# Attention block on one core: sums behind shifted scores in two slots, gate rows later in batch 0, a mixture ahead of rows in the last batch

## The chip, the core and the metric

The kernel runs on one core of a Trainium2 chip. TensorE (PE in the profile) multiplies matrices and transposes, VectorE (DVE) reduces and combines, ScalarE (ACT) evaluates functions and copies, GpSimd (POOL) does elementwise work on SBUF alone, and SyncE (SP) issues most of the transfers. The metric is the device time of one execution in microseconds; the median of the runs counts.

## The reference

One layer over 8 batches of 1024 rows with 256 features. Six modulation rows per batch (shift, scale and gate for attention and for the feed-forward part) come from a small matrix product. Attention normalises the rows and modulates them, and projects queries, keys and values for 16 heads of 16. Row 0 attends to all rows ("global"), and rows 1 to 1023 are cut into 8 windows of 64 at a stride of 128, each of which attends to itself; rows outside the windows get nothing but the bias. A feed-forward part with weights reduced to signs times a scale follows.

```python
h = _layernorm(x, axis=-1) * (1 + ca) + sa
x = x + ga * _L0_attn_ref(h, Wq, bq, Wk, bk, Wv, bv, Wo, bo)
h = _layernorm(x, axis=-1) * (1 + cb) + sb
x = x + gb * _L0_ffn_ref(h, w1, b1, w2, b2)
...
aw = jnp.einsum('bwqhd,bwkhd->bwhqk', qw, kw) * scale
ap = jax.nn.softmax(aw, axis=-1)
ctx = jnp.einsum('bwhqk,bwkhd->bwqhd', ap, vw)
```

## The kernel before

Each engine has an instruction list of its own, written by hand, and runs it in that order; engines meet at semaphores (`wait_ge`, `then_inc`). There is no scheduler: the order of the calls in `iteration` is the order on the engine.

The program has a set-up (to about 33 us), batches 0 to 6 by `iteration(b, par)`, the last batch by `last_batch`, and 16 feed-forward units of 512 rows by `unit_iteration`. Batches 1 to 4 are a hardware loop of two batches a turn; the others are written out. Batch b also prepares batch b + 1 (transposed rows X, keys K, queries Q) and finishes batch b - 1 (the output rows W).

The window attention of one batch goes in four slots m = 0 to 3 of four heads each. For a slot:

- PE `scores(b, m)` (line 641) writes two banks of scores. It waits on `shifted` until the slot before it has left those banks.
- DVE `shift_scores(b, m)` takes the row maxima (`row_max`, line 1343) and subtracts them into `prob` (line 1349), which raises `shifted`.
- ACT `exponentials(b, m)` (line 1134) replaces `prob` by its exponential.
- DVE `invert_sums(b, m)` adds the rows up (`row_sum`, line 1358) and takes reciprocals (`row_inv`, line 1362). The inverses of two slots are spread by POOL (`inv_wide`) and needed from the second and fourth slot on.
- PE `turn_probs` (line 655) transposes the probabilities, ACT copies them (`prob_t`), and PE `mix` (line 672) multiplies them with the values.

Other names in the prediction: PE `project_v` writes V0 and V1 (lines 581 to 583) and ACT `take_values` copies them into `v_diag` (line 1110). ACT `modulate` (lines 1073, 1074) writes `h_hi` and `h_full`, and POOL `low_h` (line 1894) their difference `h_lo`. DVE `statistics` ends with two small operations on SBUF tiles alone, `neg_mean` (line 1383) and `var_eps` (line 1385), and is followed by `gate_out` (`attn_tmp`, line 1429). The global row goes DVE `global_max` (`g_max`), PE `global_hop` (line 713), DVE `global_top` (`g_top`, line 1443), PE `global_hop_back` (line 718), DVE `global_shift` (`g_shift`), ACT `global_exp`, PE `global_turn` (line 725), DVE `take_turn` (`g_prob_t`), PE `global_mix` (line 733), DVE `take_mix`. DVE makes the gate rows in the set-up (`gate_rows`, lines 1849 to 1854) and raises `gates_ready`. SP stores them, loads them back for batch 0, and behind that, in its list, loads the first half of the rows of batch 2 into `x_pair`:

```python
sp.wait_ge(gates_ready, 1)
sp.dma_start(gates, gate_rows[:]).then_inc(gates_stored, 16)
sp.dma_start(g_x_again[:], x[:, 0, :]).then_inc(g_again_loaded, 16)
sp.wait_ge(gates_stored, 16)
load_gate(0, 0)
sp.dma_start(g_gate[:], gates[:, 0:E]).then_inc(g_again_loaded, 16)
sp.wait_ge(xn_ready[0], 2)
load_x_ln(2, 0)
```

DVE reads those rows in `statistics(2, 0)`, in batch 0, ahead of `invert_sums(0, 1)` and `shift_scores(0, 2)`. In batch 6 `first_unit_statistics` (line 1589) stands in place of statistics and waits for a load of the first feed-forward rows. `window_out` (line 691) writes the output rows W0 and W1 into banks that ACT must have left, and POOL `add_rest` (line 1908) and `add_win_bias` (line 1916) add biases to whole rows (`x_rest`, `x_win`).

Of the kernel before, what the change touches and what calls it, by code (L numbers as in the profile page):

```python
# [28 lines left out]
DVE_BEFORE, DVE_FIRST, DVE_STEPS = 22, 9, 12  # L29
# [134 lines left out]
def adaln_block(nc, x, wq, bq, wk, bk, wv, bv, wo, bo, w1, w1t, b1, w2t, b2, ct, wmod, wkt, ident_in, hmask_in, out):  # L164
# [3 lines left out]
    with ExitStack() as ctx, ExitStack() as early:  # L168
# [265 lines left out]
        last, last_par = NB - 1, (NB - 1) % 2  # L434
# [140 lines left out]
        def _(pe):  # L575
# [139 lines left out]
            def global_hop_back(b):  # L715

                pe.wait_ge(small_free, small_use(b, HOP))
                nc.tensor.matmul(small[:, P:P + 1], g_top[:], ones[0:1, 0:1], start=True, stop=True).then_inc(small_full, 1)
# [137 lines left out]
            def iteration(b, par):  # L856
# [5 lines left out]
                if isinstance(b, int) and b == 0:  # L862
                    global_hop(0)
                project_v(b, 1)
                if isinstance(b, int) and b == 0:
                    global_hop_back(0)
# [4 lines left out]

                if isinstance(b, int) and b == 0:

                    pe.wait_ge(gates_ready, 1)
                turn_probs(b, 0)
                turn_x(b + 1, 1 - par, 0, 0)
                turn_x(b + 1, 1 - par, 0, 1)
                global_turn(b)
                scores(b, 2)
# [24 lines left out]
            def last_batch():  # L904
# [11 lines left out]
                turn_first_unit(1)  # L916
                window_out(last - 1, 1 - last_par, 0)
                global_mix(last, last_par)
# [133 lines left out]
            gate_products()  # L1052
            batches(pe, iteration)
# [4 lines left out]
        def _(act):  # L1058
# [132 lines left out]
            def iteration(b, par):  # L1191
# [12 lines left out]
                copy_turned(b, 0)  # L1204
                modulate(b + 1, 1 - par, 0, 0)
                modulate(b + 1, 1 - par, 0, 1)
                if isinstance(b, int) and b == last - 2:
                    act.wait_ge(w_loaded, 16 * 5)
                    nc.scalar.activation(ffn.w2_sign, w2t_raw, ACT.Sign).then_inc(signs_ready, 1)
# [114 lines left out]
        def _(dve):  # L1324
# [274 lines left out]
            def iteration(b, par):  # L1599
# [4 lines left out]
                global_shift(b)  # L1604
                if prev:
                    shift_scores(b, 0)
# [3 lines left out]
                if prev:  # L1610
                    invert_sums(b, 0)

                    shift_scores(b, 1)
                    take_context(b - 1, 1 - par, 1)
# [10 lines left out]
                take_mix(b)  # L1625
                if not after:
                    first_unit_statistics()
                invert_sums(b, 2)

                shift_scores(b, 3)  # L1630
# [212 lines left out]
            shift_scores(0, 1)  # L1843
            dve.wait_ge(mod_rest_full, 1)
# [11 lines left out]
            global_top(0)  # L1856
            statistics(1, 1)
            invert_sums(0, 0)
# [223 lines left out]
```

## Time and profile before

| what | us |
|---|---|
| median of 3 runs | 536.75 (536.6 to 540.14) |
| profiled execution, its own time | 536.82 |
| span of the profiled execution | 535.0 |
| PE busy | 512.6 (96%) |
| DVE busy | 434.6 (81%) |
| ACT busy | 374.0 (70%) |
| POOL busy | 292.3 (55%) |

The span runs from the first to the last instruction. A busy PE is not a PE at its peak, since matmuls overlap. A row of the timeline has start, duration, engine, line, operation, output and inputs, the count where equal neighbours were merged, and in brackets the idle time of the engine just before it with what ended it. Rows of PE and DVE may overlap by some hundredths, because an operation drains while the next starts.

### The profile page before, as it was taken

The page shows a single profiled execution, that of the slowest core. Times are in us where ns is not written, and L with a number is a line of the kernel's source. Part 1 is how long each engine was busy: PE and PEld are TensorE (multiplying, and loading weights), DVE is VectorE, ACT ScalarE, POOL GpSimd, SP SyncE. Part 2 cuts the span into 40 slices and gives each one's busy share as a digit, 9 for nine tenths or more (in the row PEclk, how much of TensorE's full clock was granted, in tenths as well). Part 3 has the DMA queues.
Part 4 walks back from the last instruction along what each step waited for, and adds up shares of the span by engine and source line. Part 5 has one row for each costly group of instructions (what it writes and reads, how often), then busy time and mean ns, then how long its engine had stood idle before and what let it go on. Part 6 is the DMA issues. An engine that isn't in the chain of part 4 may idle for free.

```text
span 535.0 us, 14207 instructions
## 1 busy us (share of the span) xinstructions
PE 512.6 (96%) x5156; PEld 437.0 (82%) x5156; DVE 434.6 (81%) x1052; ACT 374.0 (70%) x594; POOL 292.3 (55%) x270
## 2 busy tenths in 40 slices
PE   8998999998999999999999999999999999999997
PEld 7775877877787877868777899898999989999996
DVE  5887998988888988888887878887888888878762
ACT  2547786868688696878777677666767766676750
POOL 4116356271826436371648667655766765576643
PEclk8998999999999999999999999999999999999999
DMA  8727660815345180452521222212122212212112
GB/s 211 211 56 191 183 168 6 217 30 163 88 112 136 41 206 3 113 136 75 114 75 56 89 88 91 66 65 89 58 79 88 88 57 70 88 61 79 39 41 81
DMA packets 52209, 52.32 MB, mean 98 GB/s; under 512 B 3608, under 2 KB 51376, under 8 KB 52152
## 3 DMA queue, kind: packets, MB, share of 16 engines
q1 hardware_dynamic: 48808, 48.22, 32.1%
q10 hardware_dynamic: 3344, 3.31, 2.2%
q8 instruction: 39, 0.64, 0.5%
q14 instruction: 18, 0.15, 0.1%
HBM read 34.72 MB, written 16.79 MB: 96 GB/s over the span
## 4 chain that ended last, share of the span: by engine, by line
PE 61%; DVE 14%; issue 7%; ACT 5%; POOL 5%; DMA 4%; SPq 2%; ACTq 0%; POOLq 0%; DVEq 0%
PE bank L961 19%; PE bank L989 18%; PE bank L691 4%; PE bank L641 4%; DVE row_max L1343 3%; DVE row_sum L1358 3%; DVE prob L1349 3%; PE bank L940 2%; PE bank L655 2%; PE bank L581 2%; PE bank L583 2%; PE bank L582 2%; ACT v_diag L1110 2%; ACT prob L1134 2%; DMA x_pair<-in_x 2%
## 5 line engine op out<-in xcount | busy, mean ns | idle before, releaser
L989 PE MATMUL bank<-signs,act_hi 128*128 128x256 f32 x512 | 120.6, 278 | 0.7 <-DVE act_lo L1738 0.4
L1282 ACT ACTIVATE bank<-bank,ffn_small 128x512 f32<-128x512 f32 x128 | 95.4, 754 | 36.9 <-PE bank L961 36.9
L989 PE MATMUL bank<-signs,act_lo 128*128 128x256 f32 x512 | 120.2, 277 | 0.0
L1738 DVE TENSOR_TENSOR act_lo<-bank,act_hi 128x512 fp32r<-128x512 f32 x128 | 86.8, 689 | 26.2 <-ACT bank L1282 24.1
L989 PEld LDWEIGHTS bank<-signs,act_hi 128*128 128x128 f32 x512 | 96.3, 188 | 3.9 <-DVE act_lo L1738 1.3
L989 PEld LDWEIGHTS bank<-signs,act_lo 128*128 128x128 f32 x512 | 96.2, 188 | 2.5
L1280 ACT ACTIVATE act_hi<-bank,ffn_small 128x512 fp32r<-128x512 f32 x68 | 53.3, 784 | 34.1 <-PE bank L961 34.1
L2012 POOL TENSOR_TENSOR y<-y,y_tmp 128x256 f32<-128x256 f32 x64 | 47.4, 741 | 31.1 <-DVE y_tmp L1757 30.6
L1736 DVE CAST act_hi<-bank 128x512 fp32r<-128x512 f32 x60 | 41.0, 684 | 21.1 <-ACT bank L1282 21.1
L1358 DVE TENSOR_REDUCE row_sum<-prob 128x16 f32<-128x1024 f32 x32 | 38.9, 1214 | 18.6 <-ACT prob L1134 18.4
L961 PE MATMUL bank<-h_hi,signs 128*128 128x512 f32 x128 | 52.6, 411 | 0.0
L1999 POOL TENSOR_TENSOR y<-x_pair,out_bias 128x1024 f32<-128x1024 f32 x16 | 38.5, 2405 | 25.3 <-DMA out<-y 25.1
L961 PE MATMUL bank<-f_h_hi,signs 128*128 128x512 f32 x128 | 51.6, 403 | 0.0
L961 PE MATMUL bank<-h_lo,signs 128*128 128x512 f32 x128 | 50.3, 393 | 0.0
L961 PE MATMUL bank<-f_h_lo,signs 128*128 128x512 f32 x128 | 50.2, 392 | 0.0
L1894 POOL TENSOR_TENSOR h_lo<-h_full,h_hi 128x512 fp32r<-128x512 f32 x14 | 17.9, 1276 | 57.9 <-ACT h_full L1074 57.5
L1170 ACT COPY prob_t<-bank 128x512 f32<-128x512 f32 x64 | 34.4, 593 | 14.8 <-PE bank L655 14.8
L1349 DVE TENSOR_TENSOR prob<-bank,row_max 128x512 f32<-128x512 f32 x64 | 41.2, 686 | 2.7
L1343 DVE TENSOR_REDUCE row_max<-bank 128x8 f32<-128x512 f32 x64 | 39.8, 663 | 3.1 <-PE bank L641 3.0
L641 PE MATMUL bank<-k_split,q_full 32*64 32x128 f32 x1024 | 35.3, 274 | 7.2 <-DVE prob L1349 7.1
L641 PEld LDWEIGHTS bank<-k_split,q_full 32*64 32x64 f32 x1024 | 27.8, 131 | 15.0 <-issue 8.9
L1870 POOL TENSOR_TENSOR rstd<-var_eps,neg_half 128x4 f32<-128x4 f32 x16 | 16.4, 1022 | 43.1 <-DVE var_eps L1385 43.1
(200 smaller groups left out, 1252.6 us busy)
## 6 DMA issues: line engine op xcount, KB each, us to landing
x_pair<-x_between SPq DMA_DIRECT2D x16, 512.0 KB, 3.9
out<-y SPq DMA_DIRECT2D x15, 512.0 KB, 2.9
x_pair<-in_x SPq DMA_DIRECT2D x24, 256.0 KB, 4.0
x_win<-in_x SPq DMA_DIRECT2D x16, 256.0 KB, 4.0
x_between<-x_win SPq DMA_DIRECT2D x16, 256.0 KB
x_rest<-in_x SPq DMA_DIRECT2D x8, 256.0 KB
x_between<-x_rest SPq DMA_DIRECT2D x8, 256.0 KB
f_gate_now<-gates_between SPq DMA_DIRECT2D x16, 128.0 KB, 3.8
```

The lines of the kernel that those rows point to most:

```text
L641: done = nc.tensor.matmul(score[j2][64 * par:64 * par + 64, p * P:(p + 1) * P], q_full[rows, c, tok], k_split[rows, c, :, tok], start=True ...
L961: done = nc.tensor.matmul(hidden[f % 4][:], w1_sign[:, e, f * P:(f + 1) * P], h[par][:, e, :], start=e == 0 and h is f_hi, stop=e == EC - ...
L989: done = nc.tensor.matmul(result[t % 2][:, 0:E], a[par][:, f, t * P:(t + 1) * P], w2_sign[:, f, :], start=f == 0 and a is act_hi, stop=f = ...
L1280: nc.scalar.activation(act_hi[par][:, f, :], bank, ACT.Gelu, scale=alpha1[:, f:f + 1], bias=bias1[:, f:f + 1])
L1282: nc.scalar.activation(bank, bank, ACT.Gelu, scale=alpha1[:, f:f + 1], bias=bias1[:, f:f + 1]).then_inc(gelu_done, 1)
L1343: done = nc.vector.reduce_max(row_max[:, j2, :], rows[j2], AX)
L1349: done = nc.vector.tensor_tensor(prob[:, m % 2, j2 * 512:(j2 + 1) * 512].rearrange("q (s k) -> q s k", k=WIN), rows[j2], row_max[:, j2, :] ...
L1358: nc.vector.reduce_sum(row_sum[:, c, m % 2, :], prob[:, m % 2, :].rearrange("q (s k) -> q s k", k=WIN), AX).then_inc(dve_step, 1)
L1736: nc.vector.tensor_copy(act_hi[par][:, f, :], bank).then_inc(f_step, 1)
L1738: nc.vector.tensor_tensor(act_lo[par][:, f, :], bank, act_hi[par][:, f, :].bitcast(F32), ALU.subtract).then_inc(act_lo_ready, 1)
L1999: nc.gpsimd.tensor_tensor(y[:, par, :, :], x_in[:, par, :, :], out_bias[:].unsqueeze(1).broadcast_to([P, TT, E]), ALU.add).then_inc(y_star ...
L2012: nc.gpsimd.tensor_tensor(y[:, par, t, :], y[:, par, t, :], y_tmp[:, t % 2, :], ALU.add).then_inc(y_ready, 1)
```

## The change

Four edits, all of them of order alone; no instruction is added or taken away.

- DVE in batches 1 to 6: `shift_scores(b, 1)` stands ahead of `invert_sums(b, 0)`, and in batches 0 to 6 `shift_scores(b, 3)` ahead of `invert_sums(b, 2)`. In batch 6 it also stands ahead of `first_unit_statistics`.
- Set-up and batch 0: DVE does `global_top(0)` and `statistics(1, 1)` ahead of the gate rows, then `global_shift(0)`, and `invert_sums(0, 0)` moves into the batch. PE does `global_hop(0)` ahead of both halves of the values and `global_hop_back(0)` between them, and in batch 0 turns the rows and does `scores(0, 2)` ahead of `global_turn(0)` and `turn_probs(0, 0)`. ACT copies the turned probabilities behind the first two modulations.
- Last batch: PE does `global_mix` ahead of `window_out(last - 1, ..., 0)`.
- Two constants of the step counter of DVE follow the moves.

```diff
-DVE_BEFORE, DVE_FIRST, DVE_STEPS = 22, 9, 12
+DVE_BEFORE, DVE_FIRST, DVE_STEPS = 21, 10, 12
...
                 project_v(b, 0)
                 if isinstance(b, int) and b == 0:
-                    global_hop(0)
+                    global_hop_back(0)
                 project_v(b, 1)
-                if isinstance(b, int) and b == 0:
-                    global_hop_back(0)
...
-                if isinstance(b, int) and b == 0:
-
-                    pe.wait_ge(gates_ready, 1)
-                turn_probs(b, 0)
+                if prev:
+                    turn_probs(b, 0)
                 turn_x(b + 1, 1 - par, 0, 0)
                 turn_x(b + 1, 1 - par, 0, 1)
-                global_turn(b)
+                if prev:
+                    global_turn(b)
                 scores(b, 2)
+                if isinstance(b, int) and b == 0:
+                    global_turn(0)
+
+                    pe.wait_ge(gates_ready, 1)
+                    turn_probs(0, 0)
...
+                global_mix(last, last_par)
                 window_out(last - 1, 1 - last_par, 0)
-                global_mix(last, last_par)
...
-                global_shift(b)
                 if prev:
+                    global_shift(b)
                     shift_scores(b, 0)
...
                 if prev:
-                    invert_sums(b, 0)
-
                     shift_scores(b, 1)
+                invert_sums(b, 0)
+                if prev:
                     take_context(b - 1, 1 - par, 1)
                 take_turn(b, par)
...
                 take_mix(b)
+                shift_scores(b, 3)
                 if not after:
                     first_unit_statistics()
                 invert_sums(b, 2)
 
-                shift_scores(b, 3)
                 take_context(b, par, 0)
...
             shift_scores(0, 1)
+            global_top(0)
+            statistics(1, 1)
             dve.wait_ge(mod_rest_full, 1)
...
                                            ALU.mult).then_inc(gates_ready, 1)
-            global_top(0)
-            statistics(1, 1)
-            invert_sums(0, 0)
+            global_shift(0)
```

DVE at the end of the set-up and at the start of batch 0. Before:

```order
L1349 TENSOR_TENSOR prob<-bank,row_max 128x512 x2
L1845 COPY modt<-bank 128x16
L1846 TENSOR_SCALAR modt<-bank 128x16
L1849 TENSOR_SCALAR gate_sign<-bank 8x512
L1850 TENSOR_SCALAR gate_rows<-bank 8x512
L1852 SCALAR_TENSOR_TENSOR gate_rows<-gate_rows,bank 8x512
L1854 SCALAR_TENSOR_TENSOR gate_rows<-gate_sign,gate_rows 8x512
L1443 TENSOR_REDUCE g_top<-bank 1x128
L1374 BN_STATS stats<-x_pair 128x6 x4
L1377 MEMSET var_eps 128x4
L1379 BN_AGGR mean_var<-stats 128x2 x4
L1385 TENSOR_TENSOR var_eps<-var_eps,mean_var 128x4
```

The same engine and place after the change (its lines are counted in the changed file):

```order
L1355 TENSOR_TENSOR prob<-bank,row_max 128x512 x2
L1449 TENSOR_REDUCE g_top<-bank 1x128
L1380 BN_STATS stats<-x_pair 128x6 x4
L1383 MEMSET var_eps 128x4
L1385 BN_AGGR mean_var<-stats 128x2 x4
L1391 TENSOR_TENSOR var_eps<-var_eps,mean_var 128x4
L1853 COPY modt<-bank 128x16
L1854 TENSOR_SCALAR modt<-bank 128x16
L1857 TENSOR_SCALAR gate_sign<-bank 8x512
L1858 TENSOR_SCALAR gate_rows<-bank 8x512
L1860 SCALAR_TENSOR_TENSOR gate_rows<-gate_rows,bank 8x512
L1862 SCALAR_TENSOR_TENSOR gate_rows<-gate_sign,gate_rows 8x512
```

The five operations of `global_top(0)` and `statistics(1, 1)` have moved from behind the gate rows to ahead of them.

DVE in the loop over batches, from the keys of the next batch to the context of the batch before (REGISTER_ALU and ISA rows are the loop's own arithmetic and waits). Before:

```order
L1407 COPY key_now<-keys 128x64
L1358 TENSOR_REDUCE row_sum<-prob 128x16
L1360 REGISTER_ALU
L1362 RECIPROCAL row_inv<-row_sum 128x2x4x2
L1343 TENSOR_REDUCE row_max<-bank 128x8 x2
L1345 REGISTER_ALU
L1347 ISA
L1349 TENSOR_TENSOR prob<-bank,row_max 128x512 x2
```

After:

```order
L1413 COPY key_now<-keys 128x64
L1349 TENSOR_REDUCE row_max<-bank 128x8 x2
L1351 REGISTER_ALU
L1353 ISA
L1355 TENSOR_TENSOR prob<-bank,row_max 128x512 x2
L1364 TENSOR_REDUCE row_sum<-prob 128x16
L1366 REGISTER_ALU
L1368 RECIPROCAL row_inv<-row_sum 128x2x4x2
```

The sums of slot 0 have gone behind the shift of slot 1; what stands on either side is the same.

PE in the last batch, from the transposed global scores on. Before:

```order
L725 MATMUL bank<-ident,g_score 128x128 x2
L641 MATMUL bank<-k_split,q_full 64x128 x16
L845 MATMUL bank<-ident,h_full 128x128 x8
L691 MATMUL bank<-w_o,ctx_full 128x256 x4
L733 MATMUL bank<-x_n,g_prob_t 32x256 x8
```

After:

```order
L725 MATMUL bank<-ident,g_score 128x128 x2
L641 MATMUL bank<-k_split,q_full 64x128 x16
L845 MATMUL bank<-ident,h_full 128x128 x8
L733 MATMUL bank<-x_n,g_prob_t 32x256 x8
L691 MATMUL bank<-w_o,ctx_full 128x256 x4
```

The mixture (line 733) has changed places with the output rows (line 691).

## Rows read from the trace of the kernel before

**Rows 1.** Windows, batch 4: stretch, length, busy PE, PEld, DVE, ACT, POOL, PEclk, DMA, GB/s.
```profile
152.00:182.30 30.30, 29.27 (x420) 23.49 (x419) 26.10 (x64) 23.59 (x43) 15.48 (x13) 1.00 0.41 110
```

**Rows 2.** Timeline of PE, batch 4: scores of slots 2 and 3.
```profile
162.96 1.10 PE L641 MATMUL bank<-k_split,q_full 32*64 32x128 f32 x32 [0.55 <-DVE prob L1349]
...
171.22 1.10 PE L641 MATMUL bank<-k_split,q_full 32*64 32x128 f32 x32 [0.48 <-DVE prob L1349]
```

**Rows 3.** Timeline of DVE, batch 4: sums of slot 0, shift of slot 1.
```profile
158.75 1.22 DVE L1358 TENSOR_REDUCE row_sum<-prob 128x16 f32<-128x1024 f32 x1 [0.78 <-ACT prob L1134]
...
160.18 1.22 DVE L1343 TENSOR_REDUCE row_max<-bank 128x8 f32<-128x512 f32 x2
...
162.73 0.68 DVE L1418 TENSOR_TENSOR ctx_full<-bank,inv_t 128x512 f32<-128x512 f32 x1
```

**Rows 4.** Timelines of ACT, POOL and DVE, batch 4, from the values on.
```profile
156.14 1.50 ACT L1110 COPY v_diag<-bank 64x256 f32<-64x256 f32 x4 [0.80 <-PE bank L583]
...
163.89 2.62 POOL L1894 TENSOR_TENSOR h_lo<-h_full,h_hi 128x512 fp32r<-128x512 f32 x2 [8.88 <-ACT h_full L1074]
...
165.57 0.95 DVE L1383 TENSOR_TENSOR neg_mean<-mean_var,neg_one 128x4 f32<-128x4 f32 x1
...
169.87 1.29 DVE L1349 TENSOR_TENSOR prob<-bank,row_max 128x512 f32<-128x512 f32 x2
```

**Rows 5.** Instructions of line 1383, whole trace: ns shortest/median/longest, first and last start.
```profile
L1383 DVE TENSOR_TENSOR neg_mean<-mean_var,neg_one x8: 161/942/1049, 7.6 to 195.7; 128x4 f32<-128x4 f32 x8
```

**Rows 6.** The chain that ended last, batch 0: start, us, what.
```profile
36.31 0.69 DVE gate_rows L1854
...
39.94 4.21 DMA x_pair<-in_x
...
50.75 1.10 PE bank L641 x32
```

**Rows 7.** Timeline of DVE, end of the set-up and batch 0.
```profile
36.91 0.67 DVE L1443 TENSOR_REDUCE g_top<-bank 1x128 f32<-1x512 f32 x1
37.52 1.38 DVE L1374 BATCH_NORM_STATS2 stats<-x_pair 128x6 f32<-128x256 f32 x4
...
39.43 1.22 DVE L1358 TENSOR_REDUCE row_sum<-prob 128x16 f32<-128x1024 f32 x1
...
46.03 0.71 DVE L1383 TENSOR_TENSOR neg_mean<-mean_var,neg_one 128x4 f32<-128x4 f32 x1
```

**Rows 8.** Windows of batch 0, columns as in Rows 1: the granted clock.
```profile
42.00:46.00 4.00, 3.02 (x49) 1.99 (x52) 2.64 (x15) 4.00 (x7) 1.83 (x2) 0.77 0.83 202
46.00:50.00 4.00, 4.00 (x30) 2.88 (x23) 3.90 (x7) 2.72 (x5) 3.62 (x5) 0.80 0.94 242
```

**Rows 9.** Loads of x_pair (line 441), 39 to 47 us: from issue to landing.
```profile
DMA to landing us min/median/max: 3.8/4.0/4.2
```

**Rows 10.** DMA issues of 39 to 52 us: KB, us from issue to landing.
```profile
raw<-in_w2t ACTq DMA_DIRECT2D x1, 1024.0 KB, 8.1
```

**Rows 11.** Timelines of DVE, POOL and PE, batch 6, around the fourth slot.
```profile
234.43 1.41 DVE L1589 BATCH_NORM_STATS2 stats<-x_pair 128x6 f32<-128x256 f32 x4 [1.84 <-DMA x_pair<-x_between]
...
236.84 2.39 POOL L1908 TENSOR_TENSOR x_rest<-x_rest,gated_bias 128x1024 f32<-128x1024 f32 x1
...
241.00 1.10 PE L641 MATMUL bank<-k_split,q_full 32*64 32x128 f32 x32 [0.98 <-DVE prob L1349]
...
241.37 0.41 DVE L1437 TENSOR_REDUCE g_max<-g_score 128x1 f32<-128x256 f32 x1
```

**Rows 12.** Timelines of PE, POOL and DVE, last batch.
```profile
257.20 2.00 PE L691 MATMUL bank<-w_o,ctx_full 128*128 128x256 f32 x8 [1.29 <-ACT h_full L1161]
259.13 1.07 PE L733 MATMUL bank<-x_n,g_prob_t 128*32 128x256 f32 x16
...
265.73 2.35 POOL L1908 TENSOR_TENSOR x_rest<-x_rest,gated_bias 128x1024 f32<-128x1024 f32 x1
...
268.75 0.16 DVE L1713 TENSOR_TENSOR var_eps<-var_eps,mean_var 128x4 f32<-128x4 f32 x1
```

More of the change, by code:

```diff
@@ L1052, in _ @@
             gate_products()
+            global_hop(0)
             batches(pe, iteration)
@@ L1202, in iteration @@
                     take_inverse(b - 1, 1)
-                copy_turned(b, 0)
+                if prev:
+                    copy_turned(b, 0)
                 modulate(b + 1, 1 - par, 0, 0)
                 modulate(b + 1, 1 - par, 0, 1)
+                if not prev:
+                    copy_turned(b, 0)
                 if isinstance(b, int) and b == last - 2:
@@ L1610, in iteration @@
                 if prev:
-                    invert_sums(b, 0)
                     shift_scores(b, 1)
+                invert_sums(b, 0)
+                if prev:
                     take_context(b - 1, 1 - par, 1)
```

## Prediction

> **What bounds the kernel now.** I read the page's shares first: PE is busy for 96% of the span, so only a stretch in which PE waits can pay. The second half, the feed-forward units, has next to no such stretch and isn't edited. So I went through the attention part batch by batch, with the windows, the timelines of PE, DVE, ACT and POOL, and the chain.
>
> In a steady batch the reader is to see that PE waits only twice. The window of batch 4 has 29.27 us of PE in 30.30 [rows 1], and the missing 1.03 us are the two waits for `prob`, 0.55 us ahead of `scores(4, 2)` and 0.48 us ahead of `scores(4, 3)` [rows 2]. From there to the values of the next batch PE never waits. So a batch can gain 1.03 us at most, six batches 6.2 us, and the question is what these waits hang on.
>
> The first hangs on DVE's order. DVE stood idle for 0.78 us until the exponentials of slot 0 came, added them up from 158.75 to 160.18, and only then shifted slot 1, to 162.73 [rows 3]. The second wait hangs on something else. ACT starts the values at 156.14, released by PE, and is then busy without a break through the modulations that release POOL. POOL's two `h_lo` run from 163.89 to 166.51. DVE's `neg_mean` starts at 165.57 and lasts 0.95 us, to 166.52, so it ends 0.01 us behind `h_lo` [rows 4]. That is a few elements per lane; the shortest of its kind took 0.161 us, the median 0.942 [rows 5]. The long ones are those of batches 0 to 5, where `h_lo` runs. So DVE is held by POOL there. Behind the hold DVE works without a break through `gate_out`, `invert_sums(4, 1)` and `shift_scores(4, 2)`, to 171.16 [rows 4], and `scores(4, 3)` starts at 171.22.
>
> This closes a loop: values on PE, then ACT, then POOL, then the held DVE, then `scores(b, 3)`, then PE without a wait to the next values. It has no slack, and it sets the period.
>
> **Slots two and four in batches 1 to 6.** DVE now shifts slot 1 in the time in which it waited, and adds slot 0 afterwards. The work between the keys and `neg_mean` is the same, so DVE comes to `neg_mean` earlier by 0.78 us at most, at 164.79 instead of 165.57, which is inside `h_lo` still [rows 3, 4]. Nothing that ACT does ahead of `h_lo` is edited. So the hold ends when it ended before, and `scores(b, 3)` starts when it did. PE gains 0.55 us ahead of `scores(b, 2)` and waits 1.03 instead of 0.48 us ahead of `scores(b, 3)`. Price per batch: 0; bounds: nothing lost, since no engine is asked for anything later, and 1.03 us gained, if the hold were gone and PE's own work came last. In batch 5 a sign operation of ACT, and in batch 6 `mean_w1`, stand in the same gap, with the same end.
>
> In the fourth slot `shift_scores(b, 3)` moves ahead of sums that waited for ACT. PE comes to `scores(b + 1, 0)` behind a long run of its own in batches 1 to 5 and isn't waiting there: both its waits are named above [rows 1, 2]. Price 0. Who is asked later is `invert_sums(b, 2)`, whose reciprocals POOL needs with slot 3 only.
>
> **Set-up and batch 0.** Here the edit moves work onto the path. The chain runs from the gate rows, done at 37.00 (36.31 + 0.69), over SP's store, reload and the load of batch 2's rows, landed at 44.15 (39.94 + 4.21), to `statistics(2, 0)`, `invert_sums(0, 1)`, `shift_scores(0, 2)` and `scores(0, 3)` at 50.75 [rows 6]. That load is queued on SP behind `gates_ready`. The change puts `global_top(0)` and `statistics(1, 1)` ahead of the gate rows. Their prices: from 36.91 to 37.52, 0.61 us, and from 37.52 to 39.43, 1.91 us [rows 7]. So `gates_ready` is 2.52 us later, and the load lands at 46.67. Behind it DVE gets back what `neg_mean` lost to `h_lo` in this batch, 0.71 less 0.16, so 0.55 us [rows 5, 7], because `h_lo` now comes earlier: `invert_sums(0, 0)` has left the way ahead of `pick_modulation(1)`. Late by 2.52 - 0.55 = **2.0 us** at `scores(0, 3)`; bounds 1.4, if PE's other work ahead of it comes early enough to save some, and 2.5, if the hold stays. What the other moves of batch 0 gain (the hop ahead of the values, `scores(0, 2)` ahead of the turned probabilities) lies on PE and ACT before that landing and is covered by it: price 0. Behind `scores(0, 3)` PE works on without a wait to K1 of the next batch, and then ACT without one to the first exponentials of batch 1, so the delay isn't caught up.
>
> PE then stands idle longer in front of `scores(0, 3)`. Before, the granted clock was 0.77 and 0.80 in two stretches of 4 us, which is nearly half of the time at the lower of the two levels (1.2 against 2.4 GHz), and PE had been busy for only 3.02 of the 4 us in which it fell; that is 4 x 0.23 + 4 x 0.20 = 1.7 us of PE work lost [rows 8], then still beside the wait for the load. If such a stretch now falls behind `scores(0, 3)`, where nothing covers it, it costs up to 1.7 us, if it falls into the wait nothing. I take the middle, **0.8 us**.
>
> The load now runs beside a transfer of 1 MB that ACT issues in this batch (w2t). The loads of rows of that time landed 3.8 to 4.2 us after their issue, and the last of them ran beside the 1 MB one, which took 8.1 us itself [rows 9, 10]. I take 0 for it. The Trainium skill ("DMA: Bandwidth & Descriptors", section "Queues, rings and completion order") says that a DMA engine takes turns between the queues that have work for it, packet by packet, so that a load from SP and one from ACT would share evenly. By that rule my estimate is that 512 KB, which take 2.6 us at the 202 GB/s of this stretch [rows 8], take twice that, and the sum would be 2.6 us higher. The landing times above do not show it.
>
> **Batch 6.** `scores(7, 0)` waited 0.98 us for `prob`, since DVE waited for a load ahead of slot 3's shift (1.84 us, to 234.43) [rows 11]. With the shift moved ahead, PE goes on earlier. But next in PE's list is the hop, which needs `g_max`, and `g_max` stands behind the first unit's statistics and `invert_sums(6, 2)`. The statistics now start at least 0.7 us later (a shift of 2.55 us, from 160.18 to 162.73 [rows 3], in place of a wait of 1.84), so that their `neg_mean` meets `x_rest` on POOL (236.84 to 239.23) and is held to its end. So `g_max` ends at about 241.7, as before (241.78) [rows 11], and the hop starts there instead of at 242.10. Gain **0.3 us**; bounds 0 and 0.98.
>
> **Last batch.** PE waited 1.29 us for a bank and then did the output rows and, from 259.13, the mixture (1.07 us) [rows 12]. If the mixture's input is there, it now fits into the wait, and PE is 1.0 us earlier behind it. DVE's last shift follows PE, but then `var_eps` (two SBUF inputs, like `neg_mean`) would come at 267.75 and meet `x_rest` on POOL, which ends at 268.08. From 268.75 to about 268.10 it gains **0.65 us** [rows 12]. DVE, then POOL's `inv_wide`, then PE carry that into the first unit. Bounds 0.3 and 1.0.
>
> **The sum.** 536.82 (profiled execution) + 2.0 + 0.8 - 0.3 - 0.65 = 538.7. The median of the runs is 0.07 us below the profiled execution, so **538.6 us**, 0.3% above the kernel before. A measurement of this kernel can tell about 1%, 5.4 us, from no change; this is no change. Its own range is 536.2 (1.4 + 0 - 0.98 - 1.0) to 541.0 (2.5 + 1.7 and no gain).
>
> **Rivals.**
>
> *The hold gives way.* If DVE, earlier, slips past POOL, then `scores(b, 3)` is bound by PE alone, and a batch saves up to 1.03 us, six 6.2: 538.6 - 6.2 = 532.4. For it: both waits of PE name DVE. Against it: DVE would have to be ahead of `h_lo`'s start, 1.7 us earlier than before, and has 0.78 to win. Chance 0.10.
>
> *The late gate rows are covered.* If the load of batch 2's rows isn't what `statistics(2, 0)` waits for, the 2.0 and 0.8 us fall away: 536.75 - 0.95 = 535.8. For it: ACT and PE come earlier in batch 0. Against it: the chain goes through that load without a gap. Chance 0.15.
>
> *The load is stuck behind the 1 MB transfer* (slower). The load is issued 2.5 us later now, and ACT's modulations, which stand ahead of the transfer in ACT's list, aren't later, so that the two meet. If the transfer is served as one piece ahead of it, the load lands as late as that transfer did, 8.1 instead of 4.0 us from its issue [rows 9, 10], 4.1 us later: 542.7. It decides from the point at which the transfer is issued ahead of the load. Against it: the loads that landed in 4.2 us at most. Chance 0.09.
>
> **How the numbers follow.** The forecast keeps 0.66. The range leaves out the first and the third rival (0.19) and takes in the second with its ends and the bounds of the forecast: 534.8 to 541.2. Faster by over 1% (below 531.4) needs the hold to give way and batch 0 to cost nothing: 0.05. Slower by over 1% (above 542.1) is most of the third rival: 0.07. Within 1%: 0.88.
>
> **What the changed kernel's profile would show.** In steady batches PE's wait ahead of `scores(b, 2)` is gone and the one ahead of `scores(b, 3)` is about 1 us, with `neg_mean` still ending with `h_lo` and the same period. `gates_ready` comes at about 39.5, `statistics(2, 0)` starts at about 46.7 behind the load, and `scores(0, 3)` at about 52.7. In batch 6 PE waits for `g_max`; in the last batch the mixture lies ahead of the output rows. I am wrong if the period falls below 30 us, if another load than that of batch 2 is last in batch 0, or if the half clock falls on more than one batch.

## The result, and the profile after

The changed kernel takes 545.53 us (median of 13 runs, 541.61 to 548.97); the kernel before, run beside it, 538.83 us (13 runs, 536.6 to 544.94). The ratio is 1.0118 with a 95% interval of 1.0094 to 1.0142: slower by 1.2%, outside the range of the forecast. The profiled execution took 542.35 us with a span of 540.5 us, against 536.82 and 535.0; so the two traces hold 5.5 of the 6.7 us between the medians.

Where these 5.5 us arise is read from when PE starts the same operation in both traces:

| PE starts | before, us | after, us | later by |
|---|---|---|---|
| scores(0, 0), in the set-up | 20.36 | 20.66 | 0.30 |
| scores(0, 3) | 50.75 | 56.41 | 5.66 |
| scores(1, 0) | 58.39 | 66.29 | 7.90 |
| scores(6, 0) | 209.84 | 217.54 | 7.70 |
| scores(7, 0) | 241.00 | 247.62 | 6.62 |
| scores(7, 1) | 249.86 | 256.55 | 6.69 |
| the turning of the last inverses (line 853) | 276.19 | 281.73 | 5.54 |
| (end of the span) | 535.0 | 540.5 | 5.5 |

Batch 0 alone costs 7.6 us (7.90 - 0.30), batches 1 to 5 nothing, and batch 6 and the last batch give back some 1.1 us each.

The chain that ended last, after, batch 0 (start, us, what), which answers to [rows 6]:

```profile
39.12 0.69 DVE gate_rows L1862
...
42.76 7.60 DMA x_pair<-in_x
...
50.39 1.41 DVE stats L1380 x4
...
55.07 1.30 DVE prob L1355 x2
...
56.41 1.98 PE bank L641 x32
```

It is the same chain as before. The gate rows end at 39.81, 2.51 us later once the 0.30 us of the set-up are taken off. But the load takes 7.60 us from its issue instead of 4.21 [rows 6]. It goes out in two pieces of 256 KB, and this is the second; the first took 4.2 us (3.8 before). The issues of the two pieces by SP and of the 1 MB transfer of weights by ACT, after:

```profile
42.08 0.64 SPq L441 DMA_DIRECT2D x_pair<-in_x  x1
42.76 0.62 SPq L441 DMA_DIRECT2D x_pair<-in_x  x1
42.85 0.42 ACTq L1192 DMA_DIRECT2D raw<-in_w2t  x1
```

The transfer's issue begins 0.09 us behind that of the second piece and ends 0.11 us ahead of it (43.27 against 43.38). The DMA issues of 30 to 60 us, after (KB, us to landing; the transfer took 8.1 us before [rows 10]), and the two queues between 45 and 48 us, a window each (packets, MB, share of 16 engines; q1 carries what SP issues, q10 what ACT issues):

```profile
raw<-in_w2t ACTq DMA_DIRECT2D x1, 1024.0 KB, 9.5
...
x_pair<-in_x SPq DMA_DIRECT2D x3, 256.0 KB, 5.9
...
q10 hardware_dynamic: 192, 0.20, 93.2%
q1 hardware_dynamic: 31, 0.03, 9.9%
...
q10 hardware_dynamic: 232, 0.24, 87.8%
q1 hardware_dynamic: 61, 0.06, 25.4%
...
q10 hardware_dynamic: 114, 0.12, 60.9%
q1 hardware_dynamic: 102, 0.10, 51.9%
```

The load and the transfer of weights run at the same time, and the transfer moves most of the packets, 192 to 31 in the first of these three microseconds and 114 to 102 in the last. Windows, after (columns as in [rows 1], of which [rows 8] shows batch 0 before), and the timeline of PE:

```profile
50.00:54.00 4.00, 0.00 (x0) 0.00 (x0) 3.50 (x14) 0.06 (x1) 1.23 (x3) 0.65 0.57 134
54.00:58.00 4.00, 2.67 (x36) 2.30 (x36) 2.65 (x5) 1.54 (x2) 3.92 (x4) 0.50 0.13 20
58.00:62.00 4.00, 4.00 (x30) 2.27 (x22) 3.50 (x5) 0.69 (x1) 3.17 (x2) 0.57 0.74 242
```

```profile
55.18 1.08 PE L682 MATMUL bank<-ident,inv_wide 128*128 128x128 f32 x4 [6.61 <-POOL inv_wide L1891]
...
171.57 1.99 PE L691 MATMUL bank<-w_o,ctx_full 128*128 128x256 f32 x8 [0.41 <-ACT h_full L1077]
...
178.92 1.10 PE L641 MATMUL bank<-k_split,q_full 32*64 32x128 f32 x32 [0.59 <-DVE prob L1355]
```

PE is idle for 6.61 us and then works at the lower of the clock's two levels (granted clock 0.50, which is 1.2 of 2.4 GHz), where it is on the path: from scores(0, 3) to scores(1, 0) it needs 9.88 us instead of 7.64. In the steady batch 4 its waits [rows 2] now stand ahead of the output rows (0.41) and of `scores(4, 3)` (0.59), 1.00 us in all against 1.03, and the period is 30.25 us. Timelines of POOL and DVE, after, batches 4 and 6, which answer to [rows 4, 11]:

```profile
171.59 2.61 POOL L1900 TENSOR_TENSOR h_lo<-h_full,h_hi 128x512 fp32r<-128x512 f32 x2 [8.87 <-ACT h_full L1077]
...
173.27 0.95 DVE L1389 TENSOR_TENSOR neg_mean<-mean_var,neg_one 128x4 f32<-128x4 f32 x1
...
243.81 2.39 POOL L1914 TENSOR_TENSOR x_rest<-x_rest,gated_bias 128x1024 f32<-128x1024 f32 x1
...
245.53 0.69 DVE L1602 TENSOR_TENSOR neg_mean<-mean_var,neg_one 128x4 f32<-128x4 f32 x1
```

`neg_mean` still ends with `h_lo` (174.22 and 174.20), and in batch 6 with `x_rest` (246.22 and 246.20).

### The profile page after: what moved, and what is told of

Its sections match the earlier page's. It is cut to its first block, busy times and chain, and to the rows that moved or that the text cites. A ratio compares the mean times of both kernels' runs of the same rounds, so it can differ in the third digit from the quotient of the medians.

```text
span 540.5 us, 14207 instructions
## 1 busy us (share of the span) xinstructions
PE 515.8 (95%) x5156; PEld 439.1 (81%) x5156; DVE 435.8 (81%) x1052; ACT 373.6 (69%) x594; POOL 291.9 (54%) x270
## 4 chain that ended last, share of the span: by engine, by line
PE 64%; DVE 10%; ACT 9%; issue 8%; POOL 4%; DMA 3%; SPq 0%; ACTq 0%; POOLq 0%; DVEq 0%
PE bank L963 18%; PE bank L991 18%; PE bank L691 4%; PE bank L641 3%; PE bank L581 3%; PE bank L655 3%; PE bank L583 3%; PE bank L582 3%; ACT v_diag L1113 3%; PE bank L942 2%; DVE row_max L1349 2%; DMA x_pair<-in_x 2%; DVE prob L1355 2%; DVE row_sum L1364 2%; PE bank L672 2%
```

## The experiments

The theory from these two traces: the loss lies in batch 0 and has three parts, late gate rows (2.0 us), the load beside the 1 MB transfer (3.4) and PE's lower clock behind the wait (2.2); in steady batches the hold of DVE sets the period. Its rivals: the new order of PE and ACT in batch 0 costs, or the slots do. All runs were timed beside the kernel before, whose median lay between 538.44 and 539.95 us in these rounds; the ratio is to the median of the same round. The last three columns are from the traces: how far PE's scores(0, 3) stands behind scores(0, 0), scores(1, 0) behind scores(0, 3), and the period of batch 4 (scores(5, 0) behind scores(4, 0)).

| kernel | median, us | ratio (95% interval) | to (0, 3) | to (1, 0) | period |
|---|---|---|---|---|---|
| before (profile) | 538.83 | 1 | 30.39 | 7.64 | 30.26 |
| changed | 545.53 | 1.0118 (1.0094 to 1.0142) | 35.75 | 9.88 | 30.25 |
| no_batch0 | 537.91 | 0.9963 (0.9934 to 0.9993) | 30.39 | 7.64 | 30.24 |
| gates_only | 545.84 | 1.0099 (1.0064 to 1.0134) | 36.48 | 10.01 | 30.26 |
| gates_first | 539.36 | 1.0023 (0.9999 to 1.0046) | 31.24 | 7.63 | 30.26 |
| load_early | 536.13 | 0.9934 (0.9905 to 0.9964) | 29.42 | 7.64 | 30.25 |
| no_batch0_early | 537.64 | 0.9967 (0.9945 to 0.9988) | 30.00 | 7.64 | 30.27 |
| w2t_later | 543.01 | 1.0056 (1.0025 to 1.0086) | 32.65 | 10.43 | 30.25 |
| fill | 542.20 | 1.0062 (1.0040 to 1.0085) | 37.40 | 7.63 | 30.26 |
| w2t_fill | 544.14 | 1.0079 (1.0051 to 1.0108) | 33.64 | 7.65 | 30.25 |
| w2t_fill_short | 538.54 | 0.9994 (0.9972 to 1.0017) | 32.41 | 7.64 | 30.26 |
| reduce_before | 538.11 | 0.9972 (0.9951 to 0.9992) | 31.04 | 7.77 | 29.86 |
| reduce_stats | 534.88 | 0.9911 (0.9882 to 0.9941) | 29.42 | 7.63 | 29.72 |
| best | 533.95 | 0.9892 (0.9864 to 0.9921) | 29.41 | 7.63 | 29.70 |

### Which edit costs: no_batch0, gates_only, gates_first

**no_batch0** takes the slots and the last batch alone: of the diff shown above, the hunks of DVE's `iteration` that move `shift_scores(b, 1)` and `shift_scores(b, 3)`, and the exchange of `global_mix` and `window_out`.

> The kernel before with the shifts of the second and fourth slot ahead of the sums and the mixture ahead of the last rows, but set-up and batch 0 as before. Theory (the whole loss lies in batch 0, through the late gate rows): scores(1, 0) starts as before, at 58.4 us; batch 6 and the last batch gain the 1.1 us each that the changed kernel's trace shows there; span 532.8, 0.996 of the time before. Rival (the new order of the slots costs something that shows only in timed runs): 1.000 or above.

scores(1, 0) stands 38.03 us behind scores(0, 0), as before, and the ratio is 0.9963: these edits gain about 2 us by the medians (0.4 to 3.6 by the interval) and 1.5 us in the traces (span 533.5 against 535.0). In this run the hop of batch 6 waited 0.53 us for `g_max`, and scores(7, 1) gained 0.5 us, not the 1.1 us expected of batch 6.

**gates_only** is the kernel before with one exchange in DVE's set-up:

```diff
             shift_scores(0, 1)
+            global_top(0)
+            statistics(1, 1)
             dve.wait_ge(mod_rest_full, 1)
...
                                            ALU.mult).then_inc(gates_ready, 1)
-            global_top(0)
-            statistics(1, 1)
             invert_sums(0, 0)
```

> The kernel before, with global_top(0) and statistics(1, 1) of DVE ahead of the gate rows and nothing else changed. Theory (late gate rows alone make the loss): the load of batch 2's rows is issued 2.5 us later and lands near 50, scores(0, 3) starts near 56, scores(1, 0) near 66; span 541 to 543, 1.010 to 1.016 of the kernel before. Rival (the moves of PE and ACT in batch 0 make the loss): span below 537, 1.000 to 1.004.

One exchange makes the loss: scores(0, 3) comes 6.1 us later (36.48 against 30.39), with a load of 7.13 us (its second piece), and PE then runs at the lower clock (10.01 against 7.64).

**gates_first** is the changed kernel with this exchange taken back, the rest of batch 0 as changed.

> The changed kernel with DVE's gate rows back ahead of global_top(0) and statistics(1, 1), and everything else as changed, the moves of PE and ACT in batch 0 too. Theory (of the batch 0 edits only this one exchange costs): the load lands near 44.2 us, neg_mean is no longer held since h_lo comes earlier, scores(0, 3) starts 29.8 to 30.4 us and scores(1, 0) 37.4 to 38.0 us behind scores(0, 0) (30.39 and 38.03 before); 0.993 to 0.997 of the kernel before. Rival (the moves of PE and ACT cost too): scores(1, 0) 40 us or more behind scores(0, 0) and 1.000 or above.

Neither: scores(1, 0) stands 38.87 us behind scores(0, 0), 0.84 more than before, where 37.4 to 38.0 and 40 were expected. The timeline of PE in this run shows why:

```profile
37.93 0.38 PE L718 MATMUL bank<-ones,g_top 1*128 1x1 f32 x2 [2.43 <-DVE g_top L1449]
```

With `global_hop_back(0)` ahead of the second half of the values, PE waits for `g_top`, which stands behind the gate rows again; the values come late, and at the lower clock (0.51 from 40 to 42 us). The two halves of the edit belong together: the hop back ahead of V1 needs `g_top` early, and an early `g_top` makes the gate rows late. The cost of the late gate rows must be taken away elsewhere.

### What makes the load slow: load_early, no_batch0_early, w2t_later

**load_early** moves two lines of SP in the changed kernel:

```diff
             load_rows(0, 0)
+            sp.wait_ge(xn_ready[0], 2)
+            load_x_ln(2, 0)
             sp.wait_ge(gates_ready, 1)
...
             sp.dma_start(g_gate[:], gates[:, 0:E]).then_inc(g_again_loaded, 16)
-            sp.wait_ge(xn_ready[0], 2)
-            load_x_ln(2, 0)
```

> The changed kernel, with the load of batch 2's rows ahead of the wait for the gate rows in SP's list. Theory (that load's place behind the gate rows is the whole cost of the batch 0 edits): statistics(2, 0) starts behind the turned global scores, near 43 us, without waiting; scores(0, 3) starts at 49.5 to 50.5; span 531.5 to 533, 0.990 to 0.995 of the kernel before. Rival (the new order of PE and ACT in batch 0 costs as well): span 535 or more.

Timeline of DVE in this run, with no wait in front:

```profile
42.94 1.40 DVE L1380 BATCH_NORM_STATS2 stats<-x_pair 128x6 f32<-128x256 f32 x4
```

`gate_rows` is as late as in the changed kernel, and yet batch 0 is 1.0 us shorter than before (29.42 + 7.64 against 38.03). So the late gate rows cost time through this load alone. **no_batch0_early** has the early load with the old order of batch 0.

> The kernel before with the edits of the slots and of the last batch and with the early load of batch 2's rows, set-up and batch 0 else as before. Theory (in the old order of batch 0 neg_mean is held until h_lo ends at 46.7, wherever the load is; the moves of batch 0 are worth about 1 us once the load is out of the way): scores(0, 3) starts at 50.7, scores(1, 0) at 58.4, span 532.5 to 533.5, 0.993 to 0.996 of the kernel before. Rival (the early load does it all): scores(0, 3) at 49.8 and the time of the changed kernel with the early load.

It lies between: scores(0, 3) at 30.00, a gain of 0.4 by the load alone, where none was expected; the other 0.6 us of load_early are the moves of PE, ACT and DVE in batch 0. In the changed kernel they were hidden behind the load. The time missed what was expected: the ratio of 0.9967 is not told apart from the 0.9963 of no_batch0, so in the old order of batch 0 the early load shows in the trace and not in the medians.

**w2t_later** is the changed kernel with ACT issuing the 1 MB transfer a slot later:

```diff
                 exponentials(b, 1)
-                if load:
-                    load_ffn_weights(1)
...
                 if load:
+                    load_ffn_weights(1)
                     load_ffn_weights(2)
```

> The changed kernel, with the first 1 MB transfer of weights issued by ACT one slot later, behind the exponentials of slot 2 and beside the second such transfer. Theory (the load of batch 2's rows was slow because it ran beside this transfer): that load lands 4 to 4.4 us from its issue instead of 7.6, scores(0, 3) starts near 53 instead of 56.4, and the span is 537.2 with the same clock loss or 535 with none; 0.990 to 0.994 of the changed kernel, 1.000 to 1.005 of the kernel before. Rival (the load is slow by itself when it starts so late, whatever runs beside it): 7.6 us and a span of 540.5.

The load alone is fast again. The chain of this run, and its DMA issues of 30 to 66 us:

```profile
44.16 4.51 DMA x_pair<-in_x
```

```profile
raw<-in_w2t ACTq DMA_DIRECT2D x1, 1024.0 KB, 5.8
...
x_pair<-in_x SPq DMA_DIRECT2D x3, 256.0 KB, 4.3
```

The load's two pieces, with the traces put in order by how far the issue of a piece ends ahead of the transfer's (below 0: behind it; start plus length of the issues in the timelines of SP and ACT), show what decides:

| kernel | piece | its issue ends ahead of the transfer's by, us | lands, us from its issue |
|---|---|---|---|
| w2t_later | second | 10.31 | 4.51 |
| before | second | 2.45 | 4.21 |
| no_batch0 | second | 2.45 | 4.67 |
| gates_only | first | 0.61 | 4.2 |
| changed | first | 0.55 | 4.2 |
| gates_only | second | -0.06 | 7.13 |
| changed | second | -0.11 | 7.60 |
| fill | first | -0.33 | 7.5 |
| fill | second | -0.98 | 9.24 |

Every piece of this load that went out ahead of the transfer, in the other traces too, landed 3.5 to 4.7 us from its issue, and every piece that went out behind it took 7.1 us or more. Between 0.06 us behind and 0.55 us ahead no run lies. The time was 1.0056, a little above the expected 1.005, since the clock loss stayed and even grew: 10.43 us from scores(0, 3) to scores(1, 0), 2.79 more than before. PE's wait in this run, and a window behind it:

```profile
53.48 0.63 PE L682 MATMUL bank<-ident,inv_wide 128*128 128x128 f32 x4 [3.51 <-POOL inv_wide L1890]
```

```profile
54.00:58.00 4.00, 3.39 (x36) 2.74 (x36) 2.23 (x5) 1.61 (x2) 3.92 (x4) 0.50 0.51 139
```

So with a fast load, too, the wait that the late gate rows leave is followed by the lower clock.

### The clock, and whether the parts add up: fill, w2t_fill, w2t_fill_short

**fill** gives PE work in its wait:

```diff
                 project(b + 1, "K0", WK, 0)
+                if isinstance(b, int) and b == 0:
+                    keep_running(40)
                 turn_inverse(b, 0)
                 scores(b, 3)
```

> The changed kernel, with 40 multiplications of ones by ones on PE in batch 0, ahead of its wait for the spread inverses, into a bank that the mix behind it overwrites; they add work and no result. Theory (2.2 us of the loss are PE at the lower clock behind its idle 6.6 us): the granted clock stays at 1.00 or near it from 54 to 62 us, scores(1, 0) starts 7.6 to 7.7 us after scores(0, 3) instead of 9.9, span 538.3, 0.994 to 0.997 of the changed kernel. Rival (the stretch of low clock only moves, or the stretch is long for another reason): 9.9 us, span 540.5.

Windows of this run:

```profile
54.00:58.00 4.00, 4.00 (x39) 4.00 (x38) 3.85 (x14) 0.00 (x0) 2.29 (x4) 1.00 0.00 0
58.00:62.00 4.00, 3.90 (x54) 2.95 (x53) 3.07 (x6) 1.54 (x2) 3.92 (x4) 1.00 0.29 72
```

The clock stays at 1.00 and the stretch takes 7.63 us: the 2.2 us are the clock's. The profiled span of 541.7 us doesn't show the gain, since in that execution the set-up took 1.3 us more and the load 1.65 (9.24 us from its issue), and another 1.4 us lie behind scores(7, 0); the medians do, 1.0062 / 1.0118 = 0.9945. Not all of that is the clock: at the loop's second turn, in batch 3, PE stands still in the other traces for about 1 us that the chain calls "issue" (no wait that the profile shows), and this stall is missing here, which is 0.9 us (scores(3, 0) to scores(4, 0) 30.26 us against 31.17).

**w2t_fill** has both edits, with `keep_running(24)`; **w2t_fill_short** with `keep_running(14)`.

> The changed kernel with both: the first 1 MB transfer one slot later, and 24 multiplications of ones by ones ahead of PE's wait in batch 0 (added work without a result). Theory (late gate rows, the transfer beside the load and the lower clock are three separate costs that add up): what is left of batch 0's loss is the late gate rows alone, 2.0 to 2.5 us; scores(0, 3) starts 33.0 us and scores(1, 0) 40.6 to 40.8 us behind scores(0, 0) (30.39 and 38.03 before); with the gains of batch 6 and the last batch the time is that of the kernel before, 0.998 to 1.002. Rival (the three are not separate: one of the edits only helps where the other is missing): 1.004 or above, as with either alone.

This one missed by its time, 1.0079, and by 0.5 us in batch 0 (41.29 us to scores(1, 0)). The filling outlasted the wait by 1.06 us. And in batch 3, behind the usual stall (1.05 us), PE stood still a second time and then ran at the lower clock, 4.1 us in all (scores(3, 0) to scores(4, 0) 35.46 us against 31.34). The chain of this run:

```profile
131.08 2.85 issue
```

> The run with both edits again, with 14 multiplications of ones instead of 24: the longer filling outlasted the wait by 1.06 us (it ended at 56.88 us, DVE's shift at 56.30), and PE stood 2.85 us at the loop's second turn for its own instructions, which nothing in batch 0 explains. Theory (three separate costs): scores(0, 3) starts 32.5 to 32.8 us and scores(1, 0) 40.1 to 40.5 us behind scores(0, 0), so 2.1 to 2.5 us of batch 0's loss are left; the time is 0.998 to 1.002 of the kernel before if the stall for instructions is gone, 1.006 if it stays. Rival (not separate): scores(1, 0) 42 us or more behind scores(0, 0).

With the shorter filling the second stall is down to 0.72 us, scores(0, 3) stands 32.41 and scores(1, 0) 40.05 us behind scores(0, 0), and the time is 0.9994. What is left of batch 0's loss is 2.02 us, the forecast's 2.0 for the late gate rows. So the parts of the 7.6 us are 2.0, 3.4 (7.60 - 4.21) and 2.2 (9.88 - 7.64), and they add up. They aren't quite separate: w2t_later takes 3.1 us off the load (7.60 - 4.51), but its clock costs 0.55 us more (10.43 - 9.88), so only 2.55 of the 7.6 us are gone.

### The hold in steady batches: reduce_before, reduce_stats, best

**reduce_stats** is load_early with the two small operations of DVE's statistics written as reductions, with a constant column beside the variance, and `neg_mean` of the first feed-forward unit in the same way:

```diff
-        self.all_mean_var = sb("mean_var", [P, 8, 2])
+        self.all_mean_var = sb("mean_var", [P, 8, 3])
...
-                nc.vector.memset(var_eps[:, 4 * half:4 * half + 4], EPS)
+                nc.vector.memset(mean_var[:, 4 * half:4 * half + 4, 2:3], EPS)
...
-                    nc.vector.tensor_tensor(neg_mean[:], mean_var[:, 0:4, 0], neg_one[:], ALU.mult)
+                    nc.vector.reduce_sum(neg_mean[:], mean_var[:, 0:4, 0:1], AX, negate=True)
...
-                nc.vector.tensor_tensor(part, part, mean_var[:, 4 * half:4 * half + 4, 1],
-                                        ALU.add).then_inc(stats_ready, 1)
+                nc.vector.reduce_sum(part, mean_var[:, 4 * half:4 * half + 4, 1:3],
+                                     AX).then_inc(stats_ready, 1)
```

> The changed kernel with the early load, and with neg_mean and var_eps made by DVE reductions with one operand in SBUF (a negated sum over one element; a sum of the variance and a constant beside it) instead of operations with two. Theory (DVE is held by POOL's h_lo through its second SBUF operand, and this hold sets the start of scores(b, 3)): neg_mean takes under 0.3 us while h_lo runs, the wait of 0.59 us ahead of scores(b, 3) is gone, the period of a batch falls from 30.25 to 29.6 or 29.7, the span is about 530.3, 0.985 to 0.989 of the kernel before. Rival (another operation of DVE is then held, or DVE's own queue sets the period): period 30.25 and 0.993.

Timelines of POOL, DVE and PE in this run, batch 4:

```profile
162.04 2.62 POOL L1900 TENSOR_TENSOR h_lo<-h_full,h_hi 128x512 fp32r<-128x512 f32 x2 [8.87 <-ACT h_full L1077]
...
163.68 0.16 DVE L1389 TENSOR_REDUCE neg_mean<-mean_var 128x4 f32<-128x4 f32 x1
...
162.02 1.99 PE L691 MATMUL bank<-w_o,ctx_full 128*128 128x256 f32 x8 [0.42 <-ACT h_full L1077]
```

`neg_mean` takes 0.16 us in the middle of `h_lo`, PE's wait ahead of `scores(4, 3)` is gone, and the period falls by 0.53 us. The hold was real, it came from the form of the operation, and it set the period. What remains is PE's 0.42 us for ACT. Batches 1 and 2 gain 0.45 and 0.50 us, but batch 5 nothing (30.97 us against 30.99): there ACT turns weights into signs for 1.95 us, and DVE waits 1.34 us for the exponentials. The time missed what was expected, 0.9911 instead of 0.985 to 0.989, for this reason and for one in batch 6, below. **reduce_before** makes the same edit in the kernel before.

> The kernel before with neg_mean and var_eps made by reductions with one operand in SBUF, order unchanged. Theory (without the hold the old order waits only for its own first wait): the wait of 0.48 us ahead of scores(b, 3) is gone, the one of 0.55 ahead of scores(b, 2) stays, the period falls from 30.26 to 29.75 or 29.8, span about 532, 0.993 to 0.996 of the kernel before; beside the run with the new order it shows that the new order of the slots pays once the hold is gone. Rival (the hold isn't what sets the period): 30.26 and 1.000.

The period is 29.86, 0.40 less, and its wait ahead of `scores(b, 2)` stays at 0.56: without the hold the new order of the slots is worth 0.14 us a batch (29.86 - 29.72). The time gained less than expected (0.9972 instead of 0.993 to 0.996). In the traced execution PE ran at the lower clock in more of batch 0 (0.50 from 46 to 50 us; 31.04 us to scores(0, 3) against 30.39); whether this is so in the other executions wasn't shown.

In batch 6 of reduce_stats the hold sat on another operation, and PE waited 1.11 us for `g_max` behind it. Its line there, and the same line in **best**, where it is a reduction too (ns shortest, median, longest):

```diff
-                nc.vector.tensor_scalar_add(first.var_eps, first.mean_var[:, :, 1], EPS).then_inc(first.stats_ready, 1)
+                nc.vector.reduce_sum(first.var_eps, first.mean_var[:, :, 1:3], AX).then_inc(first.stats_ready, 1)
```

```profile
L1603 DVE TENSOR_SCALAR var_eps<-mean_var x1: 1883/1883/1883, 235.5 to 235.5; 128x4 f32<-128x4 f32 x1
```

```profile
L1603 DVE TENSOR_REDUCE var_eps<-mean_var x1: 151/151/151, 236.0 to 236.0; 128x4 f32<-128x8 f32 x1
```

> The changed kernel with the early load and all statistics of the attention part by reductions with one operand in SBUF, those of the first feed-forward unit in batch 6 too. In the run before, var_eps of that unit, an operation of a scalar on SBUF, was held for 1.88 us until POOL's addition ended, and PE waited 1.11 us for g_max behind it. Theory (the hold is tied to the form of the operation, not to the one that comes first): var_eps takes under 0.3 us, the wait for g_max is gone or under 0.3, the time is 0.8 to 1.1 us less than with the tensor-scalar form, 0.989 to 0.990 of the kernel before. Rival (the operation behind it is held instead): wait of 1.1 us and 0.991.

This wait of PE is gone, and **best** takes 533.95 us, 0.9892 (0.9864 to 0.9921) of the kernel before: faster than the kernel before and the changed one.

## Why the prediction was wrong, step by step

**What bounds a steady batch**: right. The period didn't change (30.25), `neg_mean` ended with `h_lo`, and reduce_stats shows that the hold set the period. Two details were off. DVE's wait shrank by 0.12 us, not up to 0.78, since it then waited 0.66 us for PE's scores of slot 1, and `neg_mean` came only 0.02 us sooner in the batch. And the price if the hold were gone, 1.03 us a batch, is 0.53 in batch 4 and nothing in batch 5: the rival with 532.4 us was too generous, because PE next waits for ACT.

**Late gate rows**: right. They came 2.51 us later, `neg_mean` gave back 0.55, and the 2.0 us stand by themselves in w2t_fill_short.

**The load beside the transfer of 1 MB**: this is the step that failed. The prediction said "I take 0 for it"; it cost 3.4 us. The reason given, that the last load of before "ran beside the 1 MB one" [rows 9, 10], was a wrong reading of the trace: that load had landed at 44.15, and up to then the transfer, issued at 42.61, had moved no packet. What two queues do beside each other stood elsewhere in the trace of before. These are the queues from 45 to 48 us, when the second half of the rows, issued by SP from 42.26 on, ran beside the transfer:

```profile
q10 hardware_dynamic: 702, 0.72, 92.8%
q1 hardware_dynamic: 135, 0.14, 17.8%
```

And the two issues were bound to meet: 2.5 us later than 39.94 is 42.5, and the transfer went out at 42.61. The rival "stuck behind the 1 MB transfer" had the meeting, its place, nearly its size (4.1 us) and the point that decides, "from the point at which the transfer is issued ahead of the load": by the ends of the issues the table above shows just that step. Its chance of 0.09 rested on the same loads of 4.2 us at most, and the range left it out. The Trainium skill ("DMA: Bandwidth & Descriptors", "Queues, rings and completion order") has the queues served in turn, which gave an estimate of 2.6 us: the right sign, and nearer than the 0. Here the share wasn't even: between 45 and 48 us q10 moved 538 packets (192 + 232 + 114) and q1 194 (31 + 61 + 102). What makes it uneven, and whether the share alone makes the landing late, wasn't shown.

**The clock**: the mechanism was right and the size off, 2.24 us against 0.8 with a bound of 1.7. The bound came from a stretch in which PE was idle for 1 of 4 us and ran at the lower level for less than half of the time [rows 8]; behind the wait of the changed kernel the granted clock was 0.50 in one stretch of 4 us and 0.57 in the next. The slow load isn't needed for it: w2t_later, with a load of 4.51 us and 3.51 us of idle PE, lost 2.79 us. So this term was too small by itself.

**The other moves of batch 0, price 0**: right while the load was last. With the load out of the way they are worth 0.6 us.

**Batch 6**: 1.0 us against 0.3, with bounds of 0 and 0.98. The hold by `x_rest` is there, but `x_rest` itself ended 0.73 us earlier against PE than before, because POOL didn't wait for the gate row's load (0.83 us before); so `g_max` was in time. In no_batch0, where POOL waited 0.75 us, the hop waited for `g_max` and the gain was 0.5, near the forecast. How much of the 1.0 us is the edit's stays open: scores(6, 0) to scores(7, 1) takes 40.02 us before and 39.01 after, but 39.14 in gates_only, which has the old order there and where DVE waited 1.18 us for its load instead of 1.84, and 38.96 to 40.00 in the other traces with the new order and the old form of the statistics.

**Last batch**: 1.15 us against 0.65, bounds 0.3 and 1.0. The mixture now runs ahead of the output rows, at 262.74, as forecast, and `var_eps` took 0.16 us: it came when `x_rest` was ending (274.28 against 274.33) and wasn't held.

**The sum**: forecast +1.85 us (2.0 + 0.8 - 0.3 - 0.65); the traces give 5.36 + 2.24 - 0.2 - 1.0 - 1.15 and 0.3 of the set-up, 5.5. The other 1.2 us between the medians lie in runs without a trace; that the landing of the load changes from run to run is likely and wasn't shown. Without the 3.4 us of the load the traces give 2.1 us, near the forecast, but that is luck in part: the clock cost 1.4 us more than forecast, and batch 6 and the last batch gave back 1.2 us more.

## What to carry to other kernels

When an edit delays a transfer, ask of every other queue what it issues at the new time, not only how long the transfer took at the old one; a landing time is evidence for its own neighbours alone. A load that doesn't depend on a semaphore shouldn't stand behind it in a queue's list: here moving two lines took the changed kernel from 1.0118 to 0.9934 of the time before, though in the old order of batch 0, where the load wasn't late, it showed nothing in the medians. And waits of 3.5 and 6.6 us on TensorE cost twice in this kernel, once as the wait and once as the clock behind it (2.8 and 2.2 us).

An engine that is held by another shows as a tiny operation with a long duration. Its form can be changed without changing what it computes: a reduction over a column beside it took 0.16 us where the operation with two operands took 0.95.

## What the runs showed of the hardware that was not expected

- Two DMA queues in use at once were not served evenly: 2.8 packets of the 1 MB transfer to one of SP's loads (538 to 194) over 3 us in the changed kernel, 5.2 (702 to 135) in the kernel before. A piece of 256 KB whose issue ended 0.06 us behind the transfer's took 7.13 us to land, one whose issue ended 0.55 us ahead of it 4.2 us.
- VectorE was held while GpSimd worked not only in an operation with two SBUF operands (0.95 us against 0.16) but, in the one case that met a GpSimd operation, in one with a scalar too (1.88 us against 0.15 as a reduction), each until GpSimd's operation ended. The Trainium skill ("SBUF — State Buffer", "Who interferes with whom") says that an operation with two SBUF inputs contends with GpSimd's reads, that one with a scalar can, and that reductions never do; the runs agree.
- GpSimd is held too. In best its `offset` on 128x4 elements, which takes 0.20 us in the kernel before, took 1.97 us and ended within 0.1 us of an operation of VectorE on a large SBUF tile that had begun first:

```profile
238.81 1.97 POOL L1958 TENSOR_TENSOR offset<-neg_mean,rstd 128x4 f32<-128x4 f32 x1
...
238.44 2.28 DVE L1585 SCALAR_TENSOR_TENSOR raw<-raw 128x2048 f32<-128x2048 f32 x1
```

- PE stands still at the loop's second turn for 0.85 to 1.38 us in all traces but one (1.03 in the kernel before, 0.86 in the changed one), without a wait that the profile shows. In w2t_fill, with 24 added multiplications in batch 0, far ahead of it, a second stall of 2.85 us follows, with 14 one of 0.72 us; in fill, with 40 and the transfer at its old place, there is none at all. What decides it stays open.
